# Two of 24 score units in twelve runs made into exponentials by VectorE, and fewer keep-warm matmuls at the last norm

## The chip, the cores and the metric

The kernel runs on the 8 cores of one Trainium2 chip, the same program on each. The metric is the device time of the slowest core, in microseconds (us). Core 7 was the slowest one of the profiled execution; all rows are of core 7.

## What is computed

Four blocks follow one another on 2,048 tokens of width 128; each adds the layer norm of its result to its input.

```python
x = x + ln(attention_with_bias(ln(x)))     # 16 heads of width 8, all 2048 x 2048 scores, then layer norm with gamma, beta
x = x + ln(latent_attention_and_experts(ln(x)))   # 4 heads, shared keys of width 32; 8 experts, the best 2 of each token
x = x + ln(window_attention(ln(x)))        # 16 heads, the last 64 tokens
x = x + ln(dequantised_ffn(ln(x)))
```

The first block is the long one. For each head: scores = q k / sqrt(128), p = exp(scores) / sum(exp(scores)), out = p v, where a bias that depends on the distance of two tokens is added to p. Here it is done by every core for all tokens, since the second block needs all keys; the other blocks are done for a core's own 256 tokens and the window before them. No maximum is taken off the scores in the usual case (a flag for large norms chooses another program path).

## The kernel before

**The main loop.** The tokens lie in four groups of 512 queries. For a group, the 16 heads are taken in runs of 3 (run 5 has one head), 6 runs per group, 24 in all; in the code a run has the number r = 6 g + n, called run n of group g here. A head has 8 score units: unit m is two matmuls (L601) of 128 keys x 512 queries each into one of three pairs of PSUM banks (m % 3), in plain words 1,024 scores per partition. ScalarE makes each unit into exponentials (L1145, one instruction per unit) and writes them to `ring`, which holds four pairs of units. TensorE then multiplies each pair of units by the values (L641, four products of 32 columns each, recorded as eight matmuls: one values group). They add up in bank 6 or 7, by the run's parity. A full run has 24 units and 12 values groups.

**Order on TensorE.** Its queue is in order, and the order is written out by hand in `main_loop`. Step by step (one step per pair of units): the scores of the unit two pairs ahead, the values group of the pair before, then what is carried, then the scores of one more unit. Scores wait for the exponential that read their bank pair (`f_p`). At step 2 of a run come the transposes of the sum of the run before (`turn_sum`, L649), once VectorE has copied it to SBUF (L1551).

**What is carried.** Work of the second block is laid into the loop by a table of (run, step, item), `CARRIED`: for each group but the last, "turn" (transposes of the group's tokens, L661), "keys", "values", for the first group four "queries", and twelve "maxima" (one matmul, L678, and one reduction on VectorE, L1420). All of them wait for the item before to be taken (`e_taken`) and for the sum of the run before to be done (`f_done`). "turn" waits for the norm of its group (`e_ready`), too. Four "shifts" come in the last full run. The products of the bias are laid into runs 1 and 2 of the first group.

**VectorE** does, for each run: the carried items of that run, then the run's sum (copy L1551, reduction L1554, reciprocal L1556, product L1558), and behind the last run of a group `finish_group`: bias, two layer norms, the residual and the norm of the second block, for 512 tokens.

**SyncE** loads a head's queries and keys two heads ahead.

**The last norm.** Behind the window attention TensorE runs `keep_warm(23, ...)`: 23 matmuls of 128 x 512 (L512) whose results nobody reads. Then it waits for the normalised tokens (`s_h`, from L1773), turns them (L517) and runs the two layers of the last block (L1067, L1072).

Of the kernel before, what the change touches and what calls it, by code (L numbers as in the profile page):

```python
# [22 lines left out]
F32R = mybir.dt.float32r  # L23
# [61 lines left out]
def _carried():  # L85

    plan = []
    for g in range(NQ - 1):
        items = [("turn", g), ("keys", g), ("values", g)]
        items += [("queries", h) for h in range(H2)] if g == 0 else []  # L90
        items += [("maxima", g, n) for n in range(H2 * T)]
        run, step = 1, 4
        for item in items:
            if step > 10:
                run, step = run + 1, 4
            plan.append((RUNS * (g + 1) + run, step, item))
            step += 1 if item[0] == "maxima" and g != 1 else 2
        assert run < RUNS - 1 - (g == NQ - 2)

    plan += [(RUNS * NQ - 2, 7 + h, ("shifts", h)) for h in range(H2)]  # L100
    return plan
# [3 lines left out]
EARLY = C - GC  # L105

# [11 lines left out]
def four_blocks(nc, out, x, w0, rows_in, part_ofin, wt_in, wproj_in, ws_in, ew_in, ebias, fc1_q, fc1_scales, fc2_q, fc2_scales,  # L118
                table, ident_c, flip_c, heads_c, fold_c, order_c, cos_c, sin_c, masks_c, near_c):
    ctx = ExitStack()  # L120
    with ctx:
# [104 lines left out]
        qrest = V[:, 0:12, :].rearrange("p c e -> p (c e)").rearrange("p (h n) -> p h n", h=H2)  # L226
        s1 = [XT[:, NT * b:NT * (b + 1)] for b in range(2)]
# [8 lines left out]
        quant = late[:, 0:3 * FF]  # L236
# [18 lines left out]
        def row(n, k):  # L255
# [31 lines left out]
                                                       sem("sum_turned"), sem("head_done"))  # L287
        s_deq = sem("weights_dequantised")
# [202 lines left out]
        def _(pe):  # L491
# [88 lines left out]

            def scores(m):
# [14 lines left out]
                if m >= 3:  # L596

                    pe.wait_ge(f_p, m - 2)
# [6 lines left out]
            def general_scores_of(m):  # L605
# [5 lines left out]
                if m >= 3:  # L611

                    pe.wait_ge(f_p, m - 2)
# [8 lines left out]
            def values(u, tile_of):  # L622
                i, s = divmod(u, STEPS)
                h, r = i % H0, run_of(i)
                k = h % RUN
                pe.wait_ge(f_p, 2 * u + 2)
                if u == 0:
# [3 lines left out]
                if s == 0 and k == 0 and r in (BIAS_RUN + 1, BIAS_RUN + 2):  # L631

                    pe.wait_ge(s_biast, 1 if r == BIAS_RUN + 1 else 3)
                if s == 0 and k == 0 and r >= 2:
# [5 lines left out]
                for j in range(4):  # L640
                    last = T_.matmul(banks[32 * j:32 * (j + 1), 6 + r % 2, :], VAUG[:, tile_of(s, j), h // RUN, START[k]:START[k] + 32],  # L641
                                     ring[:, u % RING, BANK * j:BANK * (j + 1)], start=(s == 0 and k == 0), stop=(s == STEPS - 1 and ends_run(i)))
                last.then_inc(f_pv, 1)
# [12 lines left out]
            def latent_product(number, item, bk):  # L656
                what, g = item[0:2]
                if what == "turn":
                    pe.wait_ge(e_ready, g + 1)
                    for n in range(GC):  # L660
                        last = T_.transpose(bk[:, P * n:P * (n + 1)], XN[:, GC * g + n, :], ident[:, :])  # L661
                elif what == "keys":
                    last = T_.matmul(bk, WS[:, 0:KN + D2], XT[:, BANK * g:BANK * (g + 1)], start=True, stop=True)
# [59 lines left out]
            def main_loop(scores, tile_of, first_values=False):  # L723

                def scores_of(m):
                    if m < 2 * STEPS * PASSES:
                        scores(m)

                for m in range(2):
                    scores_of(m)  # L730
# [3 lines left out]
                for m in range(2, 4):  # L734
                    scores_of(m)
                for u in range(STEPS * PASSES + 1):
                    i, s = divmod(u, STEPS)
                    if u >= 1:
                        scores_of(2 * u + 2)
                        values(u - 1, tile_of)  # L740
                    if 1 <= i < PASSES and s == 2 and ends_run(i - 1):
                        turn_sum(run_of(i - 1))
                    r = run_of(i)
                    step = u - STEPS * (i - i % H0 % RUN)
# [1132 lines left out]
```

## Time and profile before

| | |
|---|---|
| time, three runs | 674.65, 676.26, 678.03 us (median 676.26) |
| the profiled execution, own time | 677.98 us |
| its span on core 7 | 676.2 us |
| spans of the other cores | 664.2 to 670.9 us |
| PE / DVE / ACT busy | 92% / 38% / 79% |
| chain that ended last | PE 78%, DVE 10%, DMA 5%, ACT 3% |

In the rows PE is TensorE's matmuls, PEld its weight loads, DVE VectorE, ACT ScalarE. Each of them is named with its line, and "<-" names what ended an idle time. Starts are us from the start of the span. ScalarE's records begin before the one ahead has ended, so that a busy sum is less than count x mean.

### The profile page before, as it was taken

What the parts mean: (1) busy time and instruction counts of PE and PEld (TensorE: products, weight loads), DVE (VectorE), ACT (ScalarE), POOL (GpSimd) and SP (SyncE); (2) the same over time, 40 slices, a digit from 0 to 9 for tenths busy, and PEclk for the clock granted to TensorE, in tenths of its full rate; (3) what the DMA queues carried; (4) which work ended last, traced back from release to release, by engine and by line L of the source; (5) the groups of instructions that cost most, each with busy time, mean ns of one, the idle gap of its engine ahead of it and who ended that gap; (6) DMA issues with size and microseconds to landing.
All of it is one profiled execution on the core that took longest, in us unless ns stands there. A gap on an engine that the chain in (4) does not pass through costs nothing.

```text
span 676.2 us, 11382 instructions; the slowest of 8 cores (664.2 to 676.2 us)
## 1 busy us (share of the span) xinstructions
PE 622.5 (92%) x4558; PEld 227.9 (34%) x4558; DVE 256.6 (38%) x827; ACT 536.4 (79%) x633; POOL 22.5 (3%) x25
## 2 busy tenths in 40 slices
PE   3689899999999999999999999999999999798856
PEld 1232233333332232233333223332333344464433
DVE  5400210110654432246312117633212675587271
ACT  3569895999999899999999999999999544123332
POOL 4230000000000000000000000000000000001000
PEclk9979995999999999999999999999999999899988
DMA  7756243542222222222222222222221000000000
GB/s 220 204 146 123 68 97 110 135 108 80 80 77 76 75 63 74 82 64 65 87 69 63 80 78 63 71 86 65 63 82 44 1 2 1 1 0 1 2 3 9
DMA packets 25932, 47.59 MB, mean 70 GB/s; under 512 B 2864, under 2 KB 5168, under 8 KB 25744
## 3 DMA queue, kind: packets, MB, share of 16 engines
q1 hardware_dynamic: 25584, 46.51, 24.3%
q8 instruction: 40, 0.66, 0.4%
q10 hardware_dynamic: 288, 0.26, 0.2%
q14 instruction: 20, 0.16, 0.1%
HBM read 42.24 MB, written 4.52 MB: 69 GB/s over the span
## 4 chain that ended last, share of the span: by engine, by line
PE 78%; DVE 10%; DMA 5%; ACT 3%; issue 2%; SPq 1%; DVEq 0%
PE banks L641 35%; PE banks L601 24%; DMA head_q<-q_parts 2%; PE banks L678 2%; PE banks L649 2%; ACT ring L1145 2%; DMA W2s<-in_fc_scales 2%; PE banks L512 1%; PE banks L947 1%; DVE XF L1660 1%; DVE stats L1283 1%; PE banks L532 1%; PE banks L808 1%; PE banks L670 1%; PE banks L800 1%
## 5 line engine op out<-in xcount | busy, mean ns | idle before, releaser
L1145 ACT ACTIVATE ring<-banks 128x1024 f32<-128x1024 f32 x512 | 472.4, 1145 | 25.2 <-PE banks L601 24.8
L641 PE MATMUL banks<-ring,VAUG 128*32 128x512 f32 x2048 | 276.2, 611 | 0.2 <-ACT ring L1145 0.2
L601 PE MATMUL banks<-head_q,head_k 32*128 32x512 f32 x1024 | 193.7, 501 | 11.7 <-DMA head_q<-q_parts 11.4
L601 PEld LDWEIGHTS banks<-head_q,head_k 32*128 32x128 f32 x1024 | 83.3, 184 | 207.8 <-ACT ring L1145 167.1
L641 PEld LDWEIGHTS banks<-ring,VAUG 128*32 128x32 f32 x2048 | 40.7, 109 | 64.6 <-issue 61.3
L1551 DVE COPY acc_sb<-banks 128x512 f32<-128x512 f32 x24 | 16.6, 691 | 91.4 <-PE banks L641 91.4
L1420 DVE TENSOR_REDUCE group_max<-banks 128x1 f32<-128x512 f32 x36 | 24.9, 692 | 66.4 <-PE banks L678 66.4
L1554 DVE TENSOR_REDUCE added<-banks 128x108 f32<-128x432 f32 (+1 forms) x24 | 13.4, 558 | 76.7 <-PE banks L649 76.7
L1165 ACT ACTIVATE ring<-banks 128x640 f32<-128x640 f32 x32 | 20.8, 703 | 22.2 <-PE banks L801 22.2
L512 PE MATMUL banks<-QP,ident 128*128 128x512 bf16 x94 | 24.2, 416 | 5.5 <-issue 5.5
L1268 POOL TENSOR_SCALAR ring<-ring,heads 128x256 f32<-128x256 f32 x4 | 4.0, 994 | 574.0 <-DVE ring L1685 573.8
L1089 ACT ACTIVATE dev<-spread 128x4 f32<-128x4 f32 (+2 forms) x10 | 2.0, 204 | 23.4 <-DVE spread L1293 17.7
L649 PE MATMUL banks<-ident,acc_sb 128*128 128x128 f32 x96 | 15.8, 287 | 3.5 <-DVE acc_sb L1551 3.5
L800 PE MATMUL banks<-latent_q,QP 96*128 96x320 bf16 x64 | 18.2, 301 | 0.8 <-DVE latent_q L1574 0.5
L801 PE MATMUL banks<-latent_q,QP 99*128 99x320 bf16 x64 | 18.1, 299 | 0.0
L649 PEld LDWEIGHTS banks<-ident,acc_sb 128*128 128x128 f32 x96 | 10.1, 141 | 23.8 <-issue 17.6
L678 PE MATMUL banks<-QP,latent_q 96*128 96x512 bf16 x48 | 17.7, 388 | 0.0
L512 PEld LDWEIGHTS banks<-QP,ident 128*128 128x128 bf16 x94 | 9.7, 105 | 18.6 <-issue 10.3
L678 PEld LDWEIGHTS banks<-QP,latent_q 96*128 96x128 bf16 x48 | 4.4, 96 | 32.5 <-issue 30.2
L526 PE MATMUL banks<-ident,XN 128*128 128x128 f32 x16 | 3.9, 391 | 11.8 <-ACT XN L1101 11.8
L1174 ACT ACTIVATE XT<-banks 128x320 f32<-128x320 f32 x9 | 3.9, 438 | 11.8 <-PE banks L896 11.8
L808 PE MATMUL banks<-ring,VM 128*32 128x320 f32 x128 | 11.9, 444 | 0.0
(283 smaller groups left out, 480.7 us busy)
## 6 DMA issues: line engine op xcount, KB each, us to landing
head_k<-k_parts SPq DMA_DIRECT2D x64, 256.0 KB
head_q<-q_parts SPq DMA_DIRECT2D x64, 256.0 KB
eT<-in_table SPq DMA_DIRECT2D x1, 1536.0 KB, 11.7
eT<-in_ew SPq DMA_DIRECT2D x4, 384.0 KB, 6.7
X<-in_x SPq DMA_DIRECT2D x4, 256.0 KB, 6.5
k_parts<-KP SPq DMA_DIRECT2D x4, 256.0 KB, 3.3
k_parts<-XN SPq DMA_DIRECT2D x4, 256.0 KB, 3.4
q_parts<-QP SPq DMA_DIRECT2D x4, 256.0 KB, 7.0
```

Source lines behind the costliest of these rows:

```text
L512: T_.matmul(bk, ident16[:, :], QP[:, 2, 0:BANK], start=True, stop=True)
L601: last = T_.matmul(banks[:, 2 * (m % 3) + y, :], SK[b][rows_of, P * s:P * (s + 1)].bitcast(F32R), SQ[b][rows_of, :].bitcast(F32R), start=T ...
L641: last = T_.matmul(banks[32 * j:32 * (j + 1), 6 + r % 2, :], VAUG[:, tile_of(s, j), h // RUN, START[k]:START[k] + 32], ring[:, u % RING, B ...
L649: last = T_.transpose(banks[:, 6 + r % 2, P * n:P * (n + 1)], acc_sb[:, r % 2, P * n:P * (n + 1)], ident[:, :])
L678: last = T_.matmul(bk, SQ0[0:KN, h, P * t:P * (t + 1)], NK[0][0:KN, BANK * g:BANK * (g + 1)], start=True, stop=True)
L800: T_.matmul(bk, NK[0][0:KN, P * t:P * (t + 1)], SQ0[0:KN, 2 * pr + z, SEEN], start=True, stop=False)
L801: last = T_.matmul(bk, NK[1][0:KS, P * t:P * (t + 1)], SQ1[0:KS, 2 * pr + z, SEEN], start=False, stop=True)
L808: T_.matmul(banks[D2 * h:D2 * (h + 1), at, SEEN], VM[:, t, :], lprobs[:, t % RING, h, SEEN], start=(t == first), stop=(t == final))
L1145: A.activation(ring[:, u % RING, 2 * BANK * x_:2 * BANK * (x_ + 1)].rearrange("p (a n) -> p a n", a=2), banks[:, 2 * (m % 3):2 * (m % 3) + ...
L1165: A.activation(lprobs[:, t % RING, 2 * pr:2 * pr + 2, SEEN], banks[:, 2 * (m % 2):2 * (m % 2) + 2, SEEN], ACT.Exp, scale=float(D2) ** -0.5 ...
L1420: v.tensor_reduce(group_max[:, item[2], g:g + 1], bk, AX.X, ALU.max).then_inc(e_taken, 1)
L1551: v.tensor_copy(acc_sb[:, r % 2, :], bank).then_inc(f_copied, 1)
```

## The change

In runs 2, 3 and 4 of each group, units 1 and 11 of the run's 24 (counted from 0) are no longer made into exponentials by ScalarE. VectorE does it, in seven instructions of 1,024 elements per unit (`power_step`, 0 to 6). The queries' main and low parts are scaled so that a score comes out as log2(e) times the logit times 2^23. Step 0 takes the unit from PSUM, adds a constant and clips it, and writes it as integers; that frees the bank pair (`f_taken`). Steps 1 and 2 split the bits into exponent and fraction (and, xor, or). Steps 3 to 6 are a polynomial of the fraction and the product with the power of two, each with two tensors in SBUF. The two units of a run are laid side by side and get one values group of their own, `late_values`, in the next run at step 1, behind that step's values group; the transposes of such a run's sum come at step 3, not 2. ScalarE has 488 units.

VectorE's work is written out anew: in these runs the sum of the run before and the run's carried items stand between the power steps, in a fixed order. The carried items get other places: "turn" run 0, step 10 (before: run 1, step 4), "keys" run 1, step 4, "values" run 1, step 6, the queries run 1, steps 7, 8, 10, 11, the maxima steps 6, 8, 9, 10 of the pair runs (in groups 2 and 3 four of them in run 1, steps 8 to 11, the others in runs 2 and 3), the shifts run 4 of the last group, steps 6, 8, 9, 10. O, XN and the turned tokens of a group now use the first four chunks only, since the rest holds VectorE's intermediate values; the last block's integers are loaded to another place. At the last norm 7 keep-warm matmuls are left.

```diff
+        places = [(0, 10), (1, 4), (1, 6)] + ([(1, n) for n in (7, 8, 10, 11)] if g == 0 else []) + ([] if g == 0 else [(1, n) for n in (8, 9, 10, 11)])
+        places += [(run, step) for run in ((2, 3, 4) if g == 0 else (2, 3)) for step in (6, 8, 9, 10)]
...
-    plan += [(RUNS * NQ - 2, 7 + h, ("shifts", h)) for h in range(H2)]
+    plan += [(RUNS * NQ - 2, step, ("shifts", h)) for h, step in enumerate((6, 8, 9, 10))]
...
+PAIR_RUNS = tuple(RUNS * g + n for g in range(NQ) for n in (2, 3, 4))
+PAIR_AT = (1, 11)
+LATE_STEP = 1
...
-                for m in range(2):
-                    scores_of(m)
+                scores_until(1)
...
+                for v in range(len(BY_ACT) // 2 + 1):
+                    r = run_of(BY_ACT[2 * v] // (2 * STEPS)) if 2 * v < len(BY_ACT) else RUNS * NQ
+                    step = v - ACT_FIRST[r] // 2
+                    if v >= 1:
+                        scores_until(2 * v + 2)
+                        values(v - 1, tile_of)
+                    if r - 1 in PAIR_RUNS and step == LATE_STEP:
+                        late_values(r - 1, tile_of)
+                    if 1 <= r < RUNS * NQ and step == 2 + (r - 1 in PAIR_RUNS):
+                        turn_sum(r - 1)
...
-            keep_warm(23, banks[:, 1, :])
+            keep_warm(7, banks[:, 1, :])
...
+            def power_step(n, k):
...
+                if k == 0:
+                    dve.wait_ge(f_st, m + 1)
+                    v.tensor_scalar(whole.rearrange("p (a n) -> p a n", a=2), banks[:, 2 * (m % 3):2 * (m % 3) + 2, :], EXP_AT, EXP_LOWEST, ALU.add, ALU.max).then_inc(f_taken, 1)
+                    return
+                dve.wait_ge(f_power, 5 * n + k - 1)
...
+                    v.tensor_scalar(made, whole, 0x7F << 23, 0x40 << 23, ALU.bitwise_and, ALU.bitwise_xor).then_inc(f_power, 1)
...
+                    v.tensor_scalar(whole, whole, 0x7FFFFF, 0x43800000, ALU.bitwise_and, ALU.bitwise_or).then_inc(f_power, 1)
...
+                    v.scalar_tensor_tensor(bits, bits, EXP_SHIFTS[0], bits, ALU.add, ALU.mult).then_inc(f_power, 1)
...
+                    v.scalar_tensor_tensor(out, power, EXP_SHIFTS[3], out, ALU.add, ALU.mult).then_inc(f_vp, 1)
...
+                second = 2 * PAIR_RUNS.index(r - 1) + 1 if r - 1 in PAIR_RUNS else None
+                if second is not None:
+                    power_step(second, 6)
+                if r in PAIR_RUNS:
+                    one = 2 * PAIR_RUNS.index(r)
+                    power_step(one, 0)
+                    power_step(one, 1)
+                    copy_sum(r - 1)
+                    power_step(one, 2)
+                    power_step(one, 3)
+                    power_step(one, 4)
+                    take_sum(r - 1)
+                    power_step(one, 5)
+                    power_step(one + 1, 0)
+                    power_step(one, 6)
+                    if r == BIAS_RUN + 1:
+                        take_bias(1, CARRY_BANK(r))
+                    take_item()
+                    power_step(one + 1, 1)
+                    power_step(one + 1, 2)
+                    if r == BIAS_RUN + 1:
+                        take_bias(2, CARRY_BANK(r))
+                    take_item()
+                    power_step(one + 1, 3)
+                    take_item()
+                    power_step(one + 1, 4)
+                    take_item()
+                    power_step(one + 1, 5)
```

## Rows read from the trace of the kernel before

**Rows 1.** The page: VectorE's share, and the costliest group of instructions.
```profile
PE 622.5 (92%) x4558; PEld 227.9 (34%) x4558; DVE 256.6 (38%) x827; ACT 536.4 (79%) x633; POOL 22.5 (3%) x25
...
L1145 ACT ACTIVATE ring<-banks 128x1024 f32<-128x1024 f32 x512 | 472.4, 1145 | 25.2 <-PE banks L601 24.8
```

**Rows 2.** Timeline of ScalarE, 335 to 381 us: start, us, line, count.
```profile
333.97 47.88 ACT L1145 ACTIVATE ring<-banks 128x1024 f32<-128x1024 f32 x52
```

**Rows 3.** Timeline of TensorE's matmuls at a run's edge, 362 to 367 us.
```profile
362.14 1.07 PE L641 MATMUL banks<-ring,VAUG 128*32 128x512 f32 x8
...
363.14 0.66 PE L649 MATMUL banks<-ident,acc_sb 128*128 128x128 f32 x4
...
363.73 0.50 PE L601 MATMUL banks<-head_q,head_k 32*128 32x512 f32 x4
...
364.16 1.06 PE L641 MATMUL banks<-ring,VAUG 128*32 128x512 f32 x8
...
366.81 0.39 PE L678 MATMUL banks<-QP,latent_q 96*128 96x512 bf16 x1
...
367.13 0.58 PE L601 MATMUL banks<-head_q,head_k 32*128 32x512 f32 x4
```

**Rows 4.** Timeline at a place where ScalarE had starved, 230 to 231 us.
```profile
230.36 0.51 PE L601 MATMUL banks<-head_q,head_k 32*128 32x512 f32 x4
...
230.90 3.78 ACT L1145 ACTIVATE ring<-banks 128x1024 f32<-128x1024 f32 x4 [0.73 <-PE banks L601]
```

**Rows 5.** VectorE's groups by shape: busy us, mean ns, idle before.
```profile
L1420 DVE TENSOR_REDUCE group_max<-banks 128x1 f32<-128x512 f32 x36 | 24.9, 692 | 66.4 <-PE banks L678 66.4
L1551 DVE COPY acc_sb<-banks 128x512 f32<-128x512 f32 x24 | 16.6, 691 | 91.4 <-PE banks L641 91.4
L1554 DVE TENSOR_REDUCE added<-banks 128x108 f32<-128x432 f32 x20 | 12.2, 608 | 67.4 <-PE banks L649 67.4
...
L1558 DVE TENSOR_TENSOR O<-added,recip 128x96 f32<-128x96 f32 x20 | 5.2, 258 | 0.7
L1556 DVE RECIPROCAL recip<-added 128x12 f32<-128x12 f32 x20 | 4.6, 228 | 0.7
...
L1342 DVE TENSOR_TENSOR XN<-XN,rows 128x512 f32<-128x512 f32 x4 | 2.8, 691 | 0.1
...
L1510 DVE TENSOR_SCALAR W<-KP 128x512 f32<-128x512 int32 x1 | 0.4, 427 | 25.8 <-DMA W2s<-in_fc_scales 25.8
```

**Rows 6.** Timeline at group boundaries: TensorE's step 9 values, VectorE's last norm instructions.
```profile
310.34 1.06 PE L641 MATMUL banks<-ring,VAUG 128*32 128x512 f32 x8
...
314.20 1.12 DVE L1321 TENSOR_SCALAR XN<-X,mv,rstd 128x128 f32<-128x128 f32 x4
...
428.20 1.07 PE L641 MATMUL banks<-ring,VAUG 128*32 128x512 f32 x8
...
432.07 1.12 DVE L1321 TENSOR_SCALAR XN<-X,mv,rstd 128x128 f32<-128x128 f32 x4
```

**Rows 7.** Timeline of the last norm, 657 to 669 us.
```profile
657.37 0.48 DVE L1773 TENSOR_SCALAR XNo<-XF,again 128x128 f32<-128x128 f32 x2
657.65 7.62 PE L512 MATMUL banks<-QP,ident 128*128 128x512 bf16 x22 [2.43 <-issue]
...
660.16 0.15 PEld L512 LDWEIGHTS banks<-QP,ident 128*128 128x128 bf16 x1 [0.28 <-issue]
...
665.11 0.38 PE L517 MATMUL banks<-ident,XNo 128*128 128x128 f32 x2
...
666.14 1.99 PE L1067 MATMUL banks<-yT,W 128*128 128x256 f32 x8 [0.66 <-ACT yT L1082]
...
668.70 2.05 PE L1072 MATMUL banks<-W,XT 128*128 128x128 f32 x16 [0.57 <-ACT XT L1082]
```

**Rows 8.** Windows of the same stretch; the granted clock stands behind POOL's busy time.
```profile
655.00:660.00 5.00, 2.57 (x7) 0.84 (x6) 2.67 (x13) 1.90 (x4) 0.00 (x0) 0.50 0.01 3
660.00:665.00 5.00, 5.00 (x17) 1.94 (x16) 0.00 (x0) 0.00 (x0) 0.00 (x0) 0.68 0.00 0
```

More of the change, by code:

```diff
@@ L91, in _carried @@
         items += [("maxima", g, n) for n in range(H2 * T)]
[L92 to L98, printed above, removed]
-    plan += [(RUNS * NQ - 2, 7 + h, ("shifts", h)) for h in range(H2)]
+        assert len(items) == len(places)
+        plan += [(first + run, step, item) for (run, step), item in zip(places, items)]
+    plan += [(RUNS * NQ - 2, step, ("shifts", h)) for h, step in enumerate((6, 8, 9, 10))]
     return plan
@@ L639, in values, with late_values @@
                         pe.wait_ge(e_taken, 1 + max(number for number, _ in carried[r - 1].values()))
[L640 to L643, printed above, removed]
+                add_values(BY_ACT[2 * v:2 * v + 2], ring[:, v % RING, :], r, tile_of, first, r not in PAIR_RUNS and v == ACT_FIRST[r + 1] // 2 - 1)
+            def late_values(r, tile_of):
+                n = PAIR_RUNS.index(r)
+                pe.wait_ge(f_vp, 2 * n + 2)
+                add_values(BY_DVE[2 * n:2 * n + 2], exp_out, r, tile_of, False, True)
             def turn_sum(r):
@@ L723, in main_loop, with scores_until @@
             def main_loop(scores, tile_of, first_values=False):
-                def scores_of(m):
-                    if m < 2 * STEPS * PASSES:
+                sent = [0]
+                def scores_until(n):
+                    end = 2 * STEPS * PASSES if n >= len(BY_ACT) else BY_ACT[n] + 1
+                    for m in range(sent[0], end):
                         scores(m)
-                for m in range(2):
-                    scores_of(m)
+                    sent[0] = max(sent[0], end)
+                scores_until(1)
                 if first_values:
@@ L733, in main_loop @@
                     values_of(3)
[L734 to L744, printed above, removed]
+                scores_until(3)
+                for v in range(len(BY_ACT) // 2 + 1):
[8 more added lines that the diff above has]
+                        turn_sum(r - 1)
                     if r == BIAS_RUN and step >= BIAS_FROM:
@@ L1549, in _, with copy_sum, take_sum @@
+            def copy_sum(r):
+                dve.wait_ge(f_pv, SUMS_AFTER_RUN[r])
+                v.tensor_copy(acc_sb[:, r % 2, :], banks[:, 6 + r % 2, :]).then_inc(f_copied, 1)
+            def take_sum(r):
+                g, run = divmod(r, RUNS)
+                first = RUN * run
+                n = min(RUN, H0 - first)
                 bank = banks[:, 6 + r % 2, :]
-                dve.wait_ge(f_pv, STEPS * (i + 1))
-                v.tensor_copy(acc_sb[:, r % 2, :], bank).then_inc(f_copied, 1)
```

194 lines of the change are left out of this document (132 added, 62 removed).

## The prediction

> **What bounds the kernel now.** I read, in this order, the page's shares and costliest groups, ScalarE's timeline, the timeline of all engines across a run's edge, a stretch where ScalarE starved, VectorE's groups by shape, and the timelines at a group's norm and at the last norm. The 512 exponentials carry the span [rows 1]. Behind the start ScalarE never rests: 52 exponentials take 47.88 us, (47.88 - 1.1) / 51 = 0.917 us each [rows 2], so a full run of 24 lasts 22.0 us. TensorE is close behind. A values group (8 matmul records) holds its queue for 1.00 us, the transposes of a sum 0.59, two score units together 0.43, a maxima product 0.32 [rows 3]: a pair of units costs it 1.43 to 1.85 of ScalarE's 1.835 us. From the issue of scores to the start of their exponential it is 0.54 us, and a lone exponential takes about 1.05 [rows 4]: scores issued at t give an exponential that ends at t + 1.6 at the earliest. With three score bank pairs, scores k+3 go out as exponential k ends. VectorE is the idle one (38%) [rows 1].
>
> **What is removed.** 24 exponentials of 0.917 on ScalarE: 22.0 us, if nothing else then sets the pace. All 512 score units and all 256 values groups stay on TensorE. In the last norm 16 of 23 keep-warm matmuls go.
>
> **What is added on VectorE.** No row has 1,024 elements. From 512-element rows [rows 5] I add 512 / 0.96 = 533 ns for one element per cycle (the slope between 691 ns at 512 elements and 258 at 96 is 1.04 ns each), half of that for an operation with one tensor in SBUF (427 ns at 512, against 691 with two). So step 0 (from PSUM) 1.22, steps 1 and 2 0.69 each, steps 3 to 6 1.22 each; 0.03 behind each: 7.7 us per exponential, 15.5 per run. Bounds for the bit steps: 0.69 and 1.22; I take 0.69 as nearest to the integer row. With the sum's copy, reduce, reciprocal and product (1.9) and four maxima (2.9) VectorE has 20.3 us of work in a run that is to last 22 x 0.917 = 20.2. It has no slack, and it also waits. The Trainium skill (VectorE: DVE Perf Modes, The TRN2 errata) gives 58 cycles plus the elements for an SBUF operation, 1.13 us here; the 512-element row (691 ns against 594 by that formula) speaks for the longer price, and by the page's the sum below would be some 6 us lower.
>
> **A pair run, step by step.** Zero is the end of the run's first exponential, E0; u3 is its unit 3; u1 and u11 are VectorE's. The ledger uses only the durations above.
> - Order alone. u3's scores go out at 0.05, then the values of the run before, then u4's scores at 1.48: E4 is 3.08, not 2.75 (0.33 lost). Another 0.33 is lost the same way behind u11. Where the run before was a pair run too, its late values group adds 1.00 us to TensorE just ahead of u6's scores: 0.6 lost.
> - u11 is late. After u1 VectorE does one bit step and then waits in copy_sum for the late values (issued 2.91, done 4.04), ahead of steps 2, 3, 4, the sum and step 5. Step 0 of u11 ends at 11.7; u14's scores want that bank at 9.8. u14 loses 1.1 and u15, behind the values, 0.5.
> - So a pair run behind another, with VectorE on time at its start, is 20.2 + 0.33 + 0.6 + 0.33 + 1.1 + 0.5 = 23.1: worse than 22.0 by 1.05. The first of a group (no late values) is 20.2 + 0.66 = 20.8: better by 1.2.
> - With four maxima, each reduction sits in VectorE's queue ahead of a power step and waits for its product, which comes at fixed steps (6, 8, 9, 10): 2.1 us at the first, 1.3 at the second. Step 5 of the second unit ends 1.4 us into the next run; then come step 6 (2.7) and step 0 of u1 (4.0), whose bank u4 wants at 1.48. So the next run loses 2.5 more: 25.6, worse by 3.6, and where it has maxima it hands on the same 1.4. (Run 4 of group 2 has none, that of group 3 the shifts, but both inherit it.)
>
> Over the four groups: group 0 (no maxima) -1.2 + 1.05 + 1.05 = +0.9. Groups 1 to 3: first pair runs 3 x -1.2 = -3.6; six behind them at +3.6 = +21.6. Run 5 of each group takes a late values group, +0.6, and in the last one the shifts (four times two reads of 0.55 us, where a maximum has one of 0.69) make it +1.6: +3.4. The queries, keys and maxima of run 1 only move by steps and runs: zero, with 1 us to either side. Of group 0's gain of 1.2 the head loads may eat a part, since core 7 waits for them in its first runs.
>
> **The moved "turn".** It was at run 1, step 4 and goes to run 0, step 10, in groups 1 to 3. It issues four transposes and no DMA, and waits for the norm of the group before. That norm ends at 315.32 (314.20 + 1.12), while step 10 comes 1.00 behind the values group of 310.34, at 311.3 [rows 6]. TensorE stands 4.0 us; behind the wait stand its transposes and the scores of u23, whose exponential then ends at 315.37 + 0.59 + 1.6 = 317.6 in place of 313.5. The last of the three boundaries has the same distance (values at 428.20, norm done at 433.19). 3 x 4.0 = +12.1. No row reason lets that chain start sooner: its instructions are the same, and it starts from the same sum.
>
> **The last norm.** The tokens are ready at 657.85, but keep-warm matmuls, most at half clock and 0.43 us apart, hold TensorE until 665.1 [rows 7]. Seven of them end at 660.16: 4.95 us earlier. The clock was 0.50 around them; its mean of 0.68 from 660 to 665 is 3.2 us at 0.5 and 1.8 at 1.0, so it came back near 663.2 [rows 8]; the transposes and half of L1067's matmuls now fall into the slow part, +1.3: net -3.6. If the clock doesn't come back, L1067 and L1072 run at half: +3.8, net -1.1. By the Trainium skill (TensorE: Matmul & The Clock Gate, Part 1) activity is what releases the clock, so fewer matmuls could keep it down; the sum would then be 2.5 higher.
>
> Costs of nothing: the scaled low parts (VectorE behind ScalarE's main parts, 0.69 us with either operation), the scale on the copies, the buffers' new places. If that cover is gone they still keep their size.
>
> **Sum.** +0.9 - 3.6 + 21.6 + 3.4 + 12.1 - 3.6 = +30.8. The profiled execution's own time is 677.98 (span 676.2), 1.7 above the median; 677.98 + 30.8 = 708.8, and against the median of 676.26 it is 707.
>
> **Rivals.**
> - It ends faster: VectorE keeps up and TensorE's order costs nothing, so that the pace is ScalarE's alone: 676.3 - 22.0 + 12.1 - 3.6 = 663. The point that decides is that step 0 of u11 must end before 9.8; the ledger has 11.7. For it: the idle share of VectorE. Against: 15.5 us of power steps in one queue with waits. 0.08.
> - Only the order costs (0.33 twice, 0.6), VectorE is never late: 12 pair runs give 4 x -1.2 + 8 x -0.6 = -9.6, runs 5 +2.4; -9.6 + 2.4 + 12.1 - 3.6 = +1.3: 678. 0.07.
> - VectorE is late in u11 but doesn't carry it over a run's edge: 6 x 2.5 and 1 less, 691. 0.12.
> - The turn doesn't stall, since the norm ends before step 10 after all, the rest holds: 12 less, 695. Against: rows of all three boundaries. 0.05.
> - The bit steps run at one element per cycle: +0.53 four times per run, part of it hidden under the waits, about 1.3 us in 12 runs: 723. Against: the integer row at 427 ns. 0.08.
> - The change does not do what it says (units still wait for ScalarE): the count of exponentials would stay at 512. Under 0.01.
>
> **Chances and range.** Forecast 0.60: 700 to 714 by itself, from 0.6 us of error per pair run. The range takes in the two rivals just below it and nearly reaches the dear bit steps: 688 to 720. A change under 0.5% (3.4 us) is what a measurement of this kernel can't tell from none. Faster 0.09, same 0.07, slower 0.84.
>
> **What would show it.** Right: 488 exponentials; TensorE waiting for VectorE's norm at run 0, step 10 of three groups, some 4 us, ScalarE idle as long; group 0's later pair runs near 23 and those of groups 1 to 3 near 25.6; TensorE's waits for step 0 of u1 and u11; VectorE over 85% busy in pair runs; the last norm's transposes at most 2.5 us behind the tokens they turn, not 7.3. Wrong: pair runs of 20 to 21 us, or two-tensor steps well under 1.2 us.

## The result and the profile after

The kernel after takes 733.38 us (median of 4 runs, 729.63 to 735.31), the kernel before 675.74 on the same chip (674.65 to 678.03, 4 runs): a ratio of 1.081, 95% interval 1.076 to 1.086. That is 57.6 us slower, where the prediction had 30.8 slower; 733 lies outside its range of 688 to 720. (Ratios leave out executions in which one die of the chip ran at a lower clock than the other; medians and spreads given beside them don't.) The profiled execution after has an own time of 729.63 and a span of 727.8 on core 7, 51.6 more than the span of before. The parts added up below are medians over the eight cores of the profiled executions; the median span of the cores went from 667.7 to 724.4.

The page of the kernel after, its shares and groups of instructions (busy us, mean ns of one, idle before):

```profile
PE 626.2 (86%) x4542; PEld 220.4 (30%) x4542; DVE 427.3 (59%) x995; ACT 521.7 (72%) x609; POOL 22.5 (3%) x25
...
L1211 ACT ACTIVATE ring<-banks 128x1024 f32<-128x1024 f32 x488 | 457.9, 1066 | 96.1 <-PE banks L651 95.3
...
L1629 DVE SCALAR_TENSOR_TENSOR KP<-XT,KP 128x1024 f32<-128x1024 f32 x24 | 29.2, 1219 | 0.4
L1619 DVE TENSOR_SCALAR KP<-XN 128x1024 int32<-128x1024 int32 x12 | 8.3, 694 | 30.4 <-PE banks L679 30.0
...
L1611 DVE TENSOR_SCALAR XN<-banks 128x1024 int32<-128x1024 f32 x12 | 14.6, 1218 | 5.4 <-PE banks L651 5.4
```

Against [rows 1]: 488 exponentials, not 512, as meant, but ScalarE now idles 96 us ahead of them, not 25. VectorE's new instructions cost what the prediction took from 512-element rows: 1.22 us for step 0 and the steps of two tensors, 0.69 for the bit steps. TensorE works 3.7 us longer with 16 matmuls fewer, so the same matmuls take longer.

The run lengths, from the end of a run's first exponential on ScalarE to that of the next (median of the cores, worked out from ScalarE's records; run 1, whose length differs much from core to core, is left out: 24.1 before, 25.4 after). Runs 2 to 4, 8 to 10, 14 to 16 and 20 to 22 are pair runs; "end" is the end of the last run, "tail" what follows it:

```
run        0    2    3    4    5    6    7    8    9   10   11   12   13   14   15   16
before  24.7 24.0 22.0 22.0  7.3 22.0 23.3 24.5 22.0 22.0  7.3 22.0 22.4 22.0 22.0 22.0
after   24.7 22.8 25.4 24.3  7.6 26.8 26.1 25.1 27.9 27.5  7.7 26.9 23.6 20.7 26.9 27.4

run       17   18   19   20   21   22   23    end   tail
before   7.3 22.0 22.4 22.0 22.0 22.0  7.3  519.4  148.4
after    7.6 28.0 23.2 20.8 26.5 28.6  9.0  578.2  144.1
```

The signs are those of the prediction in most places: the first pair runs of groups 2 and 3 (14 and 20) take exactly its 20.8, the last run 9.0 where 8.9 was forecast, the six pair runs behind another of groups 1 to 3 are the dear ones, run 0 of each later group (6, 12, 18) loses, the end gains. The sizes are not: those six (the "dear" runs below) take 27.5 on the mean (25.6 was forecast).

What is inside a dear run shows at the edge of run 20 and run 21. TensorE's matmuls on core 7 of the kernel after (start, us, line, count, idle before and its releaser):

```profile
518.77 0.61 PE L679 MATMUL banks<-ring,VAUG 128*32 128x512 f32 x4
521.34 0.51 PE L651 MATMUL banks<-head_q,head_k 32*128 32x512 f32 x4 [1.96 <-DVE XN L1611]
521.78 1.49 PE L679 MATMUL banks<-ring,VAUG 128*32 128x512 f32 x8
523.02 1.96 PE L679 MATMUL banks<-KP,VAUG 128*32 128x512 f32 x8
524.90 0.80 PE L651 MATMUL banks<-head_q,head_k 32*128 32x512 f32 x4
...
532.93 0.79 PE L651 MATMUL banks<-head_q,head_k 32*128 32x512 f32 x2 [1.45 <-DVE O L1611]
```

VectorE, which it waits for at u4 (step 0 of u1):

```profile
518.93 1.22 DVE L1629 SCALAR_TENSOR_TENSOR KP<-XT,KP 128x1024 f32<-128x1024 f32 x1
520.07 1.22 DVE L1611 TENSOR_SCALAR XN<-banks 128x1024 int32<-128x1024 f32 x1
```

And the windows of this stretch (busy us of PE, PEld, DVE, ACT and POOL, then the granted clock, DMA share, GB/s):

```profile
518.00:522.00 4.00, 2.04 (x18) 0.57 (x22) 3.25 (x3) 1.78 (x3) 0.00 (x0) 1.00 0.21 75
522.00:526.00 4.00, 4.00 (x24) 0.83 (x20) 0.88 (x2) 2.09 (x3) 0.00 (x0) 0.57 0.01 2
526.00:532.00 6.00, 5.25 (x40) 1.65 (x32) 5.86 (x9) 5.82 (x7) 0.00 (x0) 1.00 0.30 90
532.00:539.00 7.00, 6.07 (x27) 1.37 (x27) 2.25 (x3) 3.51 (x4) 0.00 (x0) 0.54 0.13 42
```

TensorE waits 1.96 us for VectorE's step 0, works 0.95 us, and then its clock is at the lower of its two levels (1.2 GHz): a values group of 8 takes 1.96 us, not 1.00 [rows 3], two score units 0.80, not 0.50. From 532 to 539 it is down again, around the wait of 1.45 us for step 0 of u11. On this kernel's cores the granted clock is at half for 86 to 110 us in all, 66 to 84 of them inside the loop, in 14 to 20 stretches; before, for 24 to 44 in all and 1 to 17 in the loop.

The moved turn, core 7 after, all engines but the weight loads:

```profile
331.39 1.06 PE L679 MATMUL banks<-ring,VAUG 128*32 128x512 f32 x8
...
335.25 1.11 DVE L1407 TENSOR_SCALAR XN<-X,mv,rstd 128x128 f32<-128x128 f32 x4
336.51 1.09 PE L724 MATMUL banks<-ident,XN 128*128 128x128 f32 x4 [4.05 <-DVE XN L1407]
337.53 0.80 PE L651 MATMUL banks<-head_q,head_k 32*128 32x512 f32 x4
...
338.26 1.94 PE L679 MATMUL banks<-ring,VAUG 128*32 128x512 f32 x8
...
338.37 1.94 ACT L1211 ACTIVATE ring<-banks 128x1024 f32<-128x1024 f32 x2 [4.71 <-PE banks L651]
```

TensorE stands 4.05 us for the norm, where [rows 6] gave 4.0, and ScalarE 4.71 behind it. But here too what follows runs at half clock: the four transposes take 1.09 us (the four of rows 3 hold the queue for 0.59), values 1.94.

### The profile page after: what moved, and what is told of

Its sections match the earlier page's. It is cut to its first block, busy times and chain, and to the rows that moved or that the text cites. A ratio compares the mean times of both kernels' runs of the same rounds, so it can differ in the third digit from the quotient of the medians.

```text
span 727.8 us, 11506 instructions; the slowest of 8 cores (715.0 to 727.8 us)
## 1 busy us (share of the span) xinstructions
PE 626.2 (86%) x4542; PEld 220.4 (30%) x4542; DVE 427.3 (59%) x995; ACT 521.7 (72%) x609; POOL 22.5 (3%) x25
## 4 chain that ended last, share of the span: by engine, by line
PE 38%; DVE 25%; issue 3%; ACT 2%; DVEq 0%
PE banks L679 18%; PE banks L651 9%; DVE XT L1627 2%; PE banks L741 2%; ACT ring L1211 2%; DVE stats L1348 2%; DVE KP L1629 1%; DVE XT L1625 1%; DVE XN L1611 1%; DVE XN L1623 1%; DVE O L1611 1%; PE banks L1014 1%; DVE XN L1407 1%; DVE XF L1805 1%; PE banks L875 1%
## 5 line engine op out<-in xcount | busy, mean ns | idle before, releaser
L1211 ACT ACTIVATE ring<-banks 128x1024 f32<-128x1024 f32 x488 | 457.9, 1066 | 96.1 <-PE banks L651 95.3
L679 PE MATMUL banks<-ring,VAUG 128*32 128x512 f32 x1952 | 281.0, 650 | 0.3 <-issue 0.3
L651 PE MATMUL banks<-head_q,head_k 32*128 32x512 f32 x1024 | 179.9, 526 | 44.9 <-DVE XN L1611 14.8
L651 PEld LDWEIGHTS banks<-head_q,head_k 32*128 32x128 f32 x1024 | 75.2, 192 | 242.1 <-ACT ring L1211 135.7
L1230 ACT ACTIVATE ring<-banks 128x640 f32<-128x640 f32 x32 | 20.8, 702 | 22.3 <-PE banks L868 22.3
L1629 DVE SCALAR_TENSOR_TENSOR KP<-XT,KP 128x1024 f32<-128x1024 f32 x24 | 29.2, 1219 | 0.4
L1619 DVE TENSOR_SCALAR KP<-XN 128x1024 int32<-128x1024 int32 x12 | 8.3, 694 | 30.4 <-PE banks L679 30.0
L555 PE MATMUL banks<-QP,ident 128*128 128x512 bf16 x78 | 19.3, 401 | 4.9 <-issue 4.9
L712 PE MATMUL banks<-ident,acc_sb 128*128 128x128 f32 x96 | 15.7, 287 | 5.2 <-DVE acc_sb L1633 5.2
L679 PE MATMUL banks<-KP,VAUG 128*32 128x512 f32 x96 | 17.4, 807 | 1.3 <-DVE KP L1629 1.3
L1611 DVE TENSOR_SCALAR XN<-banks 128x1024 int32<-128x1024 f32 x12 | 14.6, 1218 | 5.4 <-PE banks L651 5.4
L1585 DVE TENSOR_SCALAR W<-XT 128x512 f32<-128x512 int32 x1 | 0.4, 426 | 25.6 <-DMA W2s<-in_fc_scales 25.6
```

The lines of the kernel that those rows point to most:

```text
L555: T_.matmul(bk, ident16[:, :], QP[:, 2, 0:BANK], start=True, stop=True)
L651: last = T_.matmul(banks[:, 2 * (m % 3) + y, :], SK[b][rows_of, P * s:P * (s + 1)].bitcast(F32R), SQ[b][rows_of, :].bitcast(F32R), start=T ...
L712: last = T_.transpose(banks[:, 6 + r % 2, P * n:P * (n + 1)], acc_sb[:, r % 2, P * n:P * (n + 1)], ident[:, :])
L1211: A.activation(ring[:, u % RING, 2 * BANK * x_:2 * BANK * (x_ + 1)].rearrange("p (a n) -> p a n", a=2), banks[:, 2 * (m % 3):2 * (m % 3) + ...
L1230: A.activation(lprobs[:, t % RING, 2 * pr:2 * pr + 2, SEEN], banks[:, 2 * (m % 2):2 * (m % 2) + 2, SEEN], ACT.Exp, scale=float(D2) ** -0.5 ...
L1611: v.tensor_scalar(whole.rearrange("p (a n) -> p a n", a=2), banks[:, 2 * (m % 3):2 * (m % 3) + 2, :], EXP_AT, EXP_LOWEST, ALU.add, ALU.max ...
```

## The experiments

Theory A: the ledger is right at full clock, and what it lacks is the clock that TensorE's new waits take down. Theory B: VectorE's work, the order of TensorE's queue or the moved turn cost more than the ledger has, whatever the clock.

**e1_warm_waits: matmuls put into the waits.** The kernel after, with matmuls whose result nobody reads ahead of the scores that wait for VectorE's units, and ahead of the turn:

```
 # scores that wait for step 0 of u1 (n even) or u11
+    if n % 2 == 0: ... if r > BIAS_RUN + 2: keep_warm(8, banks[:, 6 + r % 2, :])
+    elif r > BIAS_RUN + 1: ... keep_warm(8, banks[:, 6 + (r - 1) % 2, :])
 # "turn"
+    if g < NQ - 1: keep_warm(19, bk)
     pe.wait_ge(e_ready, g + 1)
```

(Cut where the dots stand. The matmuls write a bank that the loop uses too, so TensorE waits ahead of them until VectorE has taken the sum, and for u1 the carried items, of the run before.)

> The changed kernel, with keep-warm matmuls put into TensorE's new waits: 8 ahead of the scores that wait for VectorE's step 0 (of units 1 and 11), 19 ahead of the norm that 'turn' waits for; nothing else differs and no result changes. Theory A (the 22 us beyond my ledger are TensorE's clock: waits of 2 to 4 us bring dips to half clock of 3.4 or 6.8 us, in which a values group takes 1.9 us and not 1.0, so VectorE's waits grow, too): the dips inside the main loop (some 60 us in all) mostly go, later pair runs come from 28 to 29 down to about 25.6, run 0 of groups 1 to 3 from 27 to 28 down to about 26, and the time is 710 to 719. Theory B (the extra is VectorE's queue itself, the clock only shows the waits): the dips go and the time stays within 4 us of 733.

Measured: 711.77 us (710.26 to 736.47, 4 runs), ratio to before 1.055 (1.048 to 1.062); the kernel after was 1.081. The profile has 225 matmuls more (4767 against 4542), and the kernel is some 21 us faster. The time and the runs are in what theory A expects, far from B's 729 to 737. The six dear pair runs take 25.1 on all eight cores. But runs 14 and 20 went from 20.8 to 24.4: there TensorE did not wait, and the 16 matmuls were in the way.

**e7_warm_later_runs: only where there is a wait.** As e1, but both conditions ask for `r - 1 in PAIR_RUNS` as well.

> e1_warm_waits with its warm matmuls only in those of the twelve runs that stand directly behind another of them (where TensorE does wait), and the 19 ahead of the turn. Theory: in e1 the first such runs of groups 1 to 3 took 24.4 us where the kernel after takes 20.7 to 21, as 16 matmuls were put where nothing waited; left out, 3 x 3.6 = 11 us less than e1_warm_waits (711.8): 701 to 704, run 14 and 20 at about 20.8, later pair runs at 25.1 to 25.6, clock 0.97 or more. That would be the sum of the prediction (707) at a held clock. Rival: the 16 matmuls of run 14 and 20 also held the clock for what follows, and without them run 15, 16, 21 and 22 fall back to half clock at places: 708 or more, clock under 0.97.

Measured: 709.93 us (706.31 to 714.74, 4 runs), ratio 1.055 (1.048 to 1.061), own time of the profiled run 706.31. The time misses the 701 to 704 that I expected and lies where the rival put it, 708 or more. The rival's cause is out all the same: runs 14 and 20 are back at 20.8, runs 15, 16, 21 and 22 still take 25.1 on every core, and the clock is 0.970 to 0.982. I had counted 11 us from three first pair runs, but run 8 gave back only 0.4. The loop of the profiled run ends 8.4 us earlier than e1's (556.3 against 564.7), a part of which its longer tail gives back (145.2 against 140.9), and the medians are only 1.8 apart. This kernel is nearest to what the prediction's sum (707) described: all its terms, at a held clock (at half for 25 to 42 us, as in the kernel before). The edge of run 20 and run 21 again, on core 7: matmuls, step 0 of u1 on VectorE, and then windows:

```profile
499.30 1.90 PE L555 MATMUL banks<-QP,ident 128*128 128x512 bf16 x8
501.34 0.50 PE L663 MATMUL banks<-head_q,head_k 32*128 32x512 f32 x4
501.77 1.07 PE L691 MATMUL banks<-ring,VAUG 128*32 128x512 f32 x8
502.65 1.04 PE L691 MATMUL banks<-KP,VAUG 128*32 128x512 f32 x8
503.62 0.51 PE L663 MATMUL banks<-head_q,head_k 32*128 32x512 f32 x4
```

```profile
500.06 1.22 DVE L1625 TENSOR_SCALAR XN<-banks 128x1024 int32<-128x1024 f32 x1
```

```profile
498.00:502.00 4.00, 3.86 (x26) 1.26 (x30) 3.25 (x3) 1.77 (x3) 0.00 (x0) 1.00 0.18 65
502.00:506.00 4.00, 4.00 (x36) 1.14 (x32) 2.11 (x4) 3.65 (x5) 0.00 (x0) 1.00 0.14 15
506.00:512.00 6.00, 5.77 (x38) 2.02 (x30) 5.90 (x8) 4.79 (x6) 0.00 (x0) 1.00 0.27 79
512.00:519.00 7.00, 7.00 (x56) 2.00 (x58) 3.32 (x5) 6.38 (x7) 0.00 (x0) 1.00 0.23 74
```

VectorE is as late as in the kernel after (step 0 of u1 ends and the scores of u4 go out 3.5 us into the run in both), the late values take 1.04 us in place of 1.96, and the clock is 1.00 throughout.

**e2_light: VectorE's work nearly gone.** Steps 1 to 5 are left out, step 0 makes 1 + x in place of the exponential's first step and step 6 copies it, so two VectorE instructions are left of seven; the polynomial isn't computed. TensorE's order, the waits for VectorE's units and the turn are as in the kernel after.

> The changed kernel with VectorE's steps 1 to 5 left out and step 6 made a copy, so that the 24 units hold 1 + x in place of exp(x): 1.9 us of VectorE per unit in place of 7.7; TensorE's and ScalarE's instructions, the places of all items and the waits between them stay. Ledger (lateness of VectorE costs about 35 us with the clock, the order on TensorE 0.33 + 0.6 + 0.33 us per pair run, the turn 4 us three times): later pair runs 21.4 us, first ones 20.8, run 0 of groups 1 to 3 still 26 to 28, time 678 to 684. Rival (the order on TensorE, the late values and the two banks left to ScalarE cost most of it): pair runs stay above 24 us and the time above 710.

Measured: 683.68 us (681.74 to 684.14, 4 runs), ratio 1.012 (1.007 to 1.018). Pair runs behind another take 21.2 and 21.5 (ledger: 20.2 + 0.33 + 0.6 + 0.33 = 21.5), runs 14 and 20 take 20.8; runs 2 and 8 take 22.4 and 25.1 even with VectorE's work gone. So TensorE's order costs what the ledger had, and VectorE's lateness is the rest of the dear runs: at a held clock 25.1 - 21.5 = 3.6 us in each of six runs (ledger 1.1 + 0.5 + 2.5 = 4.1).

**The turn: e3_turn_back, e8_warm_turn_back, e5_light_turn_back.** In the kernel after, in e7 and in e2_light the turn goes back to run 1, step 4, and the keys, values and queries behind it; e8 has no matmuls put in at the turn.

```
-        places = [(0, 10), (1, 4), (1, 6)] + [(1, n) for n in (7, 8, 10, 11)]     (g == 0)
+        places = [(1, 4), (1, 5), (1, 7)] + [(1, n) for n in (8, 9, 10, 11)]
```

> The changed kernel with 'turn' back at run 1, step 4, 'keys' at step 5, 'values' at step 7 and the queries of the first group at steps 8 to 11. My ledger: the wait for the norm goes, 3 x 4.0 us, and with it three dips of the clock (run 0 of groups 1 to 3 from 26.7 to 27.6 down to 22.0): 3 x 4.6 to 5.6 = 14 to 17 us less, 0 to 3 us back in run 1, so 717 to 722. Rival (ScalarE is not what the stall holds up, VectorE's next run takes the time again): less than 5 us.

> e7_warm_later_runs with the turn, the keys and the values of run 1 put back (and no warm matmuls at the turn). Theory: 3 x 4 us less than e7_warm_later_runs, run 0s of groups 1 to 3 at 22.0 to 23.2 us: 689 to 692. Rival: moving the turn back brings no more than 5 us, as e3_turn_back's timed median says: 698 or more.

> The kernel after with its bit steps and polynomial left out, as in e2_light (1+x in place of the exponential, step 6 a copy), and besides with the turn, the keys and the values of run 1 put back to where the kernel before has them. Theory: the turn behind the norm costs some 4.7 us (run 0s of groups 1 to 3 at 26.9, 26.9 and 28.1 us in e2_light against 22.0, 22.0 and 22.4 to 23.2 with the turn back), three times: 683.7 - 14 = about 668 to 670, under the kernel before (675), with run 0s at 22.0 to 23.2. Rival (as e3_turn_back's median of only 5 us below the kernel after could mean): what the turn's stall costs is mostly given back by the runs that follow it, and moving it brings no more than 5 us: 678 or more.

Measured: e3 728.57 us (719.17 to 738.48, 4 runs that spread too far for an interval: 719.2, 721.5, 735.6, 738.5; the lower two are in the 717 to 722 expected); e8 694.33 (691.59 to 712.91), ratio 1.027 (1.020 to 1.034), 15.6 under e7 and 2 above the 689 to 692 expected; e5 667.93 (666.24 to 670.55), ratio 0.989 (0.984 to 0.995), 15.8 under e2 and 7 under the kernel before. In all three, runs 6 and 12 take 22.0 or 22.1. By the run lengths at a held clock (e7 against e8) the turn's wait is 4.0 or 4.1 us in each of runs 6, 12 and 18, 12.1 in all, the prediction's term; the runs behind (7, 13, 19) are 0.5, 0.3 and 0.3 longer in e8, so 11 stay. The rival of e8 and e5, that no more than 5 us come back, is out; e3's median alone had suggested it. The profiled executions of e7 and e8 are 12.1 apart, of which 3.9 is a shorter tail (141.3 against 145.2) that the turn does not explain; what else makes 15.6 of the medians stays open. Run 18 keeps 23.2 with the turn back: the transposes of run 17's sum start 5.46 us into it, 1.12 of them a wait for VectorE's copy (e9), in run 12 at 4.28. What makes the copy late stays open.

**e4_before_kw7: the last norm alone.** The kernel before with `keep_warm(7, ...)` in place of 23.

> The kernel before with 7 keep-warm matmuls at the last norm in place of 23, alone. Ledger: 3.6 us less (4.95 less of waiting, 1.3 back at half clock), 672; by the tail of the changed kernel (144.2 us behind the main loop on core 7 against 149.0) 4.8 less, 671. Rival (the clock does not come back and the two layers run at half clock): 1.1 less, 675.

Measured: 677.98 us (672.26 to 691.77, 5 runs), against 674.85 of the kernel before; no interval, and no gain shown. The two fastest, 672.3 and 673.5, lie between ledger and rival. From the start of the last norm's transposes to the end it is 11.09 us on every core of before. With 7 matmuls it was 14.85 on cores 0, 1, 2 and 4, whose clock stayed down to 5 us before the end, 11.34 on cores 3 and 6, whose clock came back, 13.1 on 5 and 7. From the tokens being ready to the end it is 18.4 us before (median of the cores), with 7 matmuls 17.1, 13.9 and 15.7 on these three groups of cores: 1.3, 4.5 and 2.7 less. Tails were 143.9 to 148.0 us. So the prediction's smaller saving (1.1) occurs, the larger (3.6) is passed, and which one a core gets is not settled by the kernel's text. In the kernel after six of eight cores got their clock back. Core 4 of it, matmuls of the last norm and windows:

```profile
706.51 2.72 PE L555 MATMUL banks<-QP,ident 128*128 128x512 bf16 x6 [2.46 <-issue]
709.02 0.63 PE L560 MATMUL banks<-ident,XNo 128*128 128x128 f32 x2
710.31 1.99 PE L1134 MATMUL banks<-yT,W 128*128 128x256 f32 x8 [0.66 <-ACT yT L1149]
```

```profile
700.00:705.00 5.00, 1.89 (x8) 1.12 (x7) 3.14 (x14) 0.20 (x1) 0.00 (x0) 0.50 0.03 8
705.00:710.00 5.00, 3.15 (x8) 1.15 (x7) 2.47 (x11) 2.20 (x5) 0.00 (x0) 0.55 0.00 0
710.00:715.00 5.00, 4.05 (x24) 3.30 (x24) 0.00 (x0) 3.51 (x7) 0.00 (x0) 1.00 0.01 3
```

The clock returned only after the seven, and L1134 (L1067 before [rows 7]) takes the same 1.99 us. The tail is 4.3 us shorter in the median.

**The queries: e11_queries_step_earlier.** Runs 7 and 8 took 51.2 us after and 47.8 before; the prediction had 46.6. In e2, with VectorE's power steps nearly gone, run 8 still took 25.1. In e8 VectorE's instructions at the edge of run 8 (which begins at 214.8, core 1) are:

```profile
212.44 0.55 DVE L1452 CAST latent_q<-banks 96x384 bf16<-96x384 f32 x1 [0.15 <-PE banks L745]
...
215.33 0.55 DVE L1452 CAST latent_q<-banks 96x384 bf16<-96x384 f32 x1 [0.16 <-PE banks L745]
...
217.51 0.55 DVE L1459 TENSOR_TENSOR latent_q<-V,latent_q 32x384 bf16<-32x384 f32 x1
218.10 1.22 DVE L1623 TENSOR_SCALAR XN<-banks 128x1024 int32<-128x1024 f32 x1
```

A query occupies VectorE for 2.9 us, a step of two exponentials is 1.83, and at steps 8 to 11 they come one upon the other; step 0 of u1 waits behind the last, which ends 3.25 us into run 8 (the expectation below has 2.83). e11 is e8 with the values at step 6 and the queries at 7 to 10.

> e8_warm_turn_back with the values and the four queries of run 7 each one step earlier (values at step 6, queries at steps 7 to 10, not 7 and 8 to 11). In e8 VectorE needs 2.90 us for each query, a step of two exponentials takes 1.83, and its last query ends 2.83 us into run 8, so that step 0 of run 8's first unit starts at 3.29 and E3 to E4 stand 3.3 us apart; run 7 and run 8 took 25.8 and 23.9 there. Theory (the prediction's nothing for the moved queries was wrong for this cause): one step earlier VectorE is free at the run's start, run 8 takes 20.8 to 21.5 us and run 7 25.5 to 26.5, the two together 46.5 to 48, against 49.7 to 52.4 in e8's cores. Rival (the loss lies in TensorE's longer query products, not in VectorE being late): the two together stay at 49.5 or more.

Measured: 692.28 and 711.98 us (2 runs, no interval); the profiled one took 692.28, e8's 694.19. Run 8 takes 21.0 on every core, so lateness was its loss. But run 7 takes 28.1, not 25.8: together 49.1, between theory and rival. A step earlier the loss moves into run 7: ScalarE waits for scores six times in it (0.52 to 1.14 us each, core 1), in e8 four times. That VectorE's queries hold it up there too is likely, but not shown. What did go are the half-clock stretches that six of e8's cores had there (51.0 to 52.4 us for the two runs; cores 1 and 5, without one, 49.8 each).

**A version from these: e6_seven_runs, e9_seven_later_maxima, e10_seven_kw7.** If a pair run is only good with VectorE on time, none should stand right behind another.

```
-PAIR_RUNS = tuple(RUNS * g + n for g in range(NQ) for n in (2, 3, 4))
+PAIR_RUNS = tuple(RUNS * g + n for g in range(NQ) for n in ((4,) if g == 1 else (2, 4)))
```

In e6 the turn, queries and maxima of group 0's planning stand about where the kernel before has them, the maxima of the other groups fill run 1 (steps 8 to 11), step 10 of run 2 and steps 4 to 10 of run 3, and 23 keep-warm matmuls are back.

> The kernel before with VectorE's two exponentials in seven runs only, none of them directly behind another such run (runs 2 and 4 of groups 0, 2 and 3, run 4 of group 1), the other work of run 1 spread so that VectorE is free in those runs, the turn where the kernel before has it, and 23 keep-warm matmuls. Theory: each such run ends two ScalarE exponentials earlier and gives 0.3 to 0.6 us of it back at its late values, so 7 x 1.17 = 8.2 us less, 2 to 4 back, and about 1 for the shifts: 669 to 673 against about 675 for the kernel before, pair runs at 20.8 to 21.5 us against 22.0. Rival: any such run costs more than it brings because TensorE's late values and the wait for VectorE's unit bring half-clock stretches, also where VectorE is on time: 678 or more, pair runs at 22.5 or more.

Measured: 680.43 us (678.52 to 682.94, 10 runs), ratio 1.009 (1.006 to 1.012): slower than before, a miss. Yet six of its seven pair runs take 20.8 and the first 22.4. The loss is in runs 15 and 21, 28.2 and 28.1 us, which are no pair runs. VectorE on core 4 at the end of run 14 (the first exponential of run 14 ends at 329.1, that of run 15 at 349.8), and then TensorE:

```profile
349.09 0.69 DVE L1494 TENSOR_REDUCE group_max<-banks 128x1 f32<-128x512 f32 x1 [9.94 <-PE banks L743]
349.70 0.68 DVE L1621 TENSOR_SCALAR KP<-O 128x1024 int32<-128x1024 int32 x1
...
354.92 1.22 DVE L1631 SCALAR_TENSOR_TENSOR KP<-XT,KP 128x1024 f32<-128x1024 f32 x1
```

```profile
348.66 0.39 PE L743 MATMUL banks<-QP,latent_q 96*128 96x512 bf16 x1
...
351.25 1.07 PE L681 MATMUL banks<-ring,VAUG 128*32 128x512 f32 x8
356.20 1.93 PE L681 MATMUL banks<-KP,VAUG 128*32 128x512 f32 x8 [3.88 <-DVE KP L1631]
```

VectorE stands idle for 9.94 us ahead of a maximum, with the bit steps of run 14's u11 queued behind it. VectorE's order takes the first carried item of a pair run ahead of these steps, and in run 14 that item's product (348.66) comes only at step 10, not at step 6 as in the kernel after. My placing caused it, not the pair run. The late values then wait 3.88 us, and the clock falls: they take 1.93 us. e9 puts these eight maxima at steps 6, 8, 9, 10 of runs 2 and 3, e10 besides takes 7 keep-warm matmuls. (e9's expectation blames the maxima of step 4 of run 15 and puts that run's start 5.5 us too early; its edit mends the right place all the same, since run 14 gets its first item at step 6. In e10's expectation "48 us" is a slip for the tail's 148.)

> e6_seven_runs with the eight last maxima of groups 2 and 3 at steps 6, 8, 9, 10 of runs 2 and 3 instead of step 10 of run 2 and steps 4 to 10 of run 3. In e6 all seven runs of two VectorE units took 20.8 us (22.4 the very first), but run 15 and run 21 took 27.6 to 28.9, for in VectorE's program the maxima of step 4 stand ahead of the bit steps and polynomial of the run before's second unit: these began at 5.35 us of run 15 and ended at 11.8, and its values waited from 7.4 to 11.85 and ran at half clock. Theory: with the first maxima at step 6 the second unit is made first, run 15 and 21 take 22.0 to 22.7, and the kernel takes 680.4 - 2 x 5.9 = 667 to 670, 5 to 8 us under the kernel before. Rival: run 15 and 21 stay over 25 us, as late values alone take the clock down there: 675 or more.

> e9_seven_later_maxima with 7 keep-warm matmuls at the last norm, not 23. Theory: where TensorE's clock comes back within them, the end of the program (48 us behind the last loop exponential, 148.4 us in e6) is 4 to 4.7 us shorter, where it stays at half, about 1 us, as e4_before_kw7's cores show both: median 1 to 4 us under e9, so 664 to 668. Rival: the slowest core is mostly one whose clock stays at half, and it costs more than the matmuls saved: above e9.

Measured: e9 675.01 us (667.76 to 713.31, 14 runs), ratio 0.993 (0.989 to 0.997); e10 673.9 (666.65 to 693.98, 7 runs), ratio 0.991 (0.987 to 0.995); the kernel before 677.55 beside them (672.23 to 688.48, 18 runs). Both are faster than both kernels of the study, by 0.7% and 0.9%, or 4.6 and 6.2 us at the ratios. In e9 runs 15 and 21 take 22.4, and the granted clock is 0.976 to 0.982, so the rival's cause is out. Its 675.0 is above the 667 to 670 that I expected and reaches the rival's 675; I had counted from 674.9 for the kernel before, which took 677.6 in this series, and 4.6 is just short of "5 to 8 under". e10's 673.9 misses its 664 to 668, too. Whether e10 is ahead of e9 the intervals leave open, but its tails are 144.5 to 148.1 us against 147.7 to 149.2, as in e4.

## Why the prediction was wrong in size

The parts, in us against before, from the medians of the run lengths over the cores. "Held clock" is e7. (The median spans after and before differ by 56.7; what stands ahead of run 0 is not in the parts.)

```
                                  predicted   after   held clock
runs 0 and 1                            0      +1.1      -0.6
group 0's pair runs 2, 3, 4           +0.9     +4.5      +3.2
runs 7 and 8                          -1.2     +3.4      +2.8
runs 14 and 20                        -2.4     -2.5      -2.4
six pair runs behind another         +21.6    +32.9     +18.6
runs 5, 11, 17, 23                    +3.4     +2.7      +2.7
turn: runs 6, 12, 18                 +12.1    +15.7     +13.4
runs 13 and 19                          0      +2.0       0.0
tail                                  -3.6     -4.3      -3.2
sum                                  +30.8    +55.5     +34.5
```

- **The step that failed: the ledger priced TensorE at full clock, through waits that it had itself forecast.** It said that TensorE would stand 4 us at each turn and that the scores of u4 and u14 would go out 2.5 and 1.1 us late in each dear run, and then went on with values at 1.00 us and transposes at 0.59. The rows after show 1.96 and 1.09. This made some 21 of the missing 25 us: 55.5 against 34.5 above, and 733.4 against 709.9 in the medians of after and e7. The only place where it asked for the clock was the last norm. The Trainium skill (TensorE: Matmul & The Clock Gate, Part 1) was cited for that place alone, with its rule that activity is what releases the clock; e1 and e7 agree with it in the loop, where matmuls in the waits bring six of the cores from 0.924 to 0.940 (cores 2 and 3 from 0.90) to 0.970 or more. The same page of the Trainium skill (section "HAM oscillation — how this bites in real kernels") describes a kernel whose waits between pieces of work take the clock down at each piece. The windows at 0.57 and 0.54 agree, and I had not weighed it for the loop.
- **Part of the near hit of e7 is luck.** Its 709.9 stands beside the forecast sum of 707, but the last column shows errors that offset each other: the forecast had the dear runs 3.0 and runs 5 to 23 0.7 too dear, runs 7 and 8 4.0, group 0's pair runs 2.3 and the turn's runs 1.3 too cheap.
- **A term put at nothing: the moved queries.** "Zero, with 1 us to either side" failed in run 8: four queries of 2.9 us of VectorE in neighbouring steps make this pair run late at its start. With run 7 it is +2.8 at a held clock, where the forecast was -1.2; their load on VectorE I had not added up.
- **The first group** missed by 2.3 at a held clock. Run 2 takes 22.4 in e2, e5, e6 and e9 alike, and in the kernel after step 0 of its u11 ends in time (9.1), so it is not VectorE that sets it; whether it is the head loads, as the prediction allowed, is not shown. In run 4 e7's 8 matmuls stand ahead of u4's scores where nothing waits: these go out at 3.3 us, not 1.5. So the held-clock column is too high there.
- **A sign that did not come: "VectorE over 85% busy in pair runs".** On core 7 it is busy for 64 to 78% of them in the kernel after and 62 to 79% in e7. So it has idle time and is late all the same: the order of its queue makes it wait for others' products in between.
- **Right in mechanism and size:** the prices of the new instructions (1219, 1218 and 694 ns, for 1.22 and 0.69), which closes the rival of dear bit steps; the 20.8 of runs 14 and 20; the order's cost (21.2 and 21.5 in e2 against 21.5); the turn (4.05 in its row, 4.1 by runs, for 4.0), which closes "the turn doesn't stall"; the last run (9.0 for 8.9); 25.1 for 25.6 in the six dear runs at a held clock. There step 0 of u1 ends at 3.5 us, where the ledger had 4.0, and u4's scores wait for it, so the lateness does go over a run's edge, against the rival of 691. The two rivals that end lowest needed VectorE on time, and e2 shows what that gives: 684 with the turn's stall (the rival of order alone had 678), 668 without.
- **The price by the Trainium skill.** The Trainium skill (VectorE: DVE Perf Modes, The TRN2 errata) has a table that gave 1.13 us for an instruction that takes 1.219 here. The measurement decides, and taking the longer price from the 512-element rows was right. Below that table the same section of the Trainium skill has a formula for an fp32 addition, (N + 151) cycles at 0.96 GHz, which is 1.224 us here: that one agrees within 0.5%.
- **The last norm** was right in that there are two prices, with savings of 1.3 and 4.5 us for the forecast 1.1 and 3.6, and a third of 2.7 between them. L1067's matmuls were not slowed where the clock came back (1.99 us both times), so the 1.3 put back for them and the transposes was too much. Which price holds differs from core to core in one execution; the medians of e4 show no gain from it alone. The transposes stand 1.4 to 2.3 us behind the tokens in the kernel after, as the prediction's sign asks.

## What to carry to other kernels

Where a change makes TensorE wait a few microseconds in a stream that has kept it busy, price the matmuls behind the wait at the lower clock as well (here 1.96 us for a values group in place of 1.00, and 14 to 20 half-clock stretches of the loop per core), in every place where the ledger forecasts such a wait. Work given to an idle engine must be added up in the order of that engine's queue, the moved pieces with their real lengths: an idle share of 62% was not all slack, because each instruction stood behind waits for others' products at fixed steps. Seven loaded runs of the twelve, each with an unloaded one ahead of it, were worth 4 to 6 us, where all twelve with the moved turn cost 58.

## What the runs showed of the hardware that I had not expected

- A wait of 1.96 us on TensorE, in a stretch in which it had worked 2.04 of 4 us, was followed by a half-clock stretch (0.57 over the next 4 us); with 8 matmuls in the same wait the clock stayed 1.00. I had not expected so short a gap to bring it down.
- The clock's return at the last norm is not the same on eight cores that run the same matmuls: in e4 four of them stayed at half for 17 to 20 us, two for 14, two for 10.
- Cores 2 and 3 of the kernel after had a granted clock of 0.81 over most of the stretch from 44 to 185 us, the other six not; the run lengths above are medians over the cores, so they don't rest on these two.
- An operation of VectorE on int32 in SBUF with 1,024 elements takes 694 ns, one of two fp32 tensors 1219, and one from PSUM 1218. Against the 512-element rows of before (427 and 691 ns) each further element costs 0.52 ns in the first and 1.03 ns in the second.
